# Retrieval hops moved into the batch steps, and a new order of work around the MLP, in a fused Mamba-2, memory and MLP layer

## The chip, the core and the metric

One core of a Trainium2 chip runs the whole layer in one launch. Its engines run queues of their own and meet at semaphores: TensorE (PE in the rows; PEld are its weight loads), VectorE (DVE), ScalarE (ACT), GpSimd (POOL) and SyncE (SP), which issues the DMAs here. The metric is device time in microseconds (us), lower is better.

## What is computed

The reference, cut to its steps. There are 16 batches (NB) of 256 tokens with 128 channels; batches don't depend on one another.

```python
xn = layernorm(x)                                # no affine
# recurrent branch, per batch
z, xBC, dt = split(rmsnorm(xn, norm_w) @ in_w.T) # 256, 512, 4
xBC = silu(causal_conv1d(xBC, conv_w, 4 taps) + conv_b)
h_t = h_{t-1} * exp(dt*A) + dt*xs_t * B_t        # 4 heads of 64, state 128
y   = C_t . h_t + D_param * xs
y   = rmsnorm(y * silu(z), gnorm_w) @ out_w.T
scores = sigmoid(relu(y @ scorer_w1.T) @ scorer_w2.T)
# memory: the 50 best-scored tokens over a threshold fill a pool
pool, counts = update_memory(y, scores, summ_w)  # 50 x 64
# one retrieval hop
attn = softmax(mask((y @ q_w.T) @ (pool @ k_w.T).T / 4))
retrieved = attn @ (pool @ v_w.T)
gate = sigmoid(concat([y, retrieved]) @ gate_w.T)
s = xn + y + gate * retrieved * retrieve_mask
# MLP branch with +-1 weights: 256 -> 512 -> 512 -> 128
g = silu(mlp(concat([xn, -xn])))
out = x + s * g
```

## The kernel before

**Stages of a batch.** Everything is kept for all batches in SBUF (xall, yall, yTall, gall). Each of the five engine blocks has functions named by the piece of work they issue, a function `step(b, par, half)` that calls them for b = 0 to 14 in a hand-written order, and a `last_step` for b = 15 and everything that is left. `steps` runs them. There is no planner: the order of calls is the order in each engine's queue, and a wait on a semaphore holds up all that stands behind it on that engine.

Within step b the kernel finishes the recurrence and the MLP of batch b, prepares batch b+1 (normalisation, projection, convolution, softplus of dt, the cumulative sums), projects y of batch b-1 out, scores it, and, for r = b-2 (LAG = 2), picks the 50 tokens of batch r.

**The names used below.** On TensorE: `x_by_token` (L420) opens the step; `layer1` (L511), `layer2` (L523, in quarters) and `layer3` (L535) are the MLP; `gated_T` (L466), `norm_T` (L371), `out_proj` (L477), `scores` (L429), `dt_proj` (L379), `segment` (L442, three a step), `y_T` (L483), `conv_proj` (L394), `z_proj` (L403), `cum` (L412) and `recur` (L452 to L457) serve the recurrence; `scorer` (L491), `scorer_row` (L498), `key_T` (L544), `gather` (L550) and `pool_vectors` (L555) score and pick. A hop is `logits` (L572 to L577), `attention_T` (L583) and `retrieve` (L602, L604). On ScalarE a hop has `soft_exp`, `attention_out` and `gate_tanh`; on VectorE `least`, `attention` and `retrieved`; on GpSimd `final`. `x_out` (L811) on ScalarE copies what `x_by_token` wrote and so marks the start of a step.

**GpSimd's order in a step**: `scale_x` (L1366, waits for xtok of `x_out`), `rms`, `skip_x`, `softplus` (L1386 on, some 20 short links, waits for `exp_dt` of ScalarE), `norm` (L1344 on), `keep_onehot`, `base_sum(b-3)` (L1432 to L1443, five instructions), `split_cum` (L1406 to L1411). `split_cum` gives `parts_ready`, on which SyncE's `relayout` issues four small DMAs; when they land (`rows_in`), TensorE's first `segment` of the next step may start.

**The hops.** In the kernel before no hop runs in a step. All 16 stand in `last_step`, among the work of batch 15 and then by themselves, in the order logits(i+2), attention_T(i+1), retrieve(i). `base_sum(r)` has by then put (x-normalised + y) * g + x into yall, so `final(r)` is two instructions (times gall, plus yall), and SyncE stores all 16 results after its last step. The hop's PSUM banks rotate, `pW(r)` over three and `pR(r)` over four banks, which only become free in `last_step`.

Of the kernel before, what the change touches and what calls it, by code (L numbers as in the profile page):

```python
# [34 lines left out]
LAG = 2  # L35
# [13 lines left out]
def layer_kernel(nc, x, norm_w, in_w, conv_w, conv_b, dt_bias, A_log, D_param, gnorm_w, out_w,  # L49
# [10 lines left out]
    with ctx:  # L60
# [156 lines left out]
        def pH(b):  # L217

            return (pX if b == NB - 1 else pG)[0:HID, 0:T]

        def pW(r):

            return (pA, pG, pB)[r % 3]

        def pR(r):

            return (pY, bank[1], bank[7], bank[0])[r % 4]
# [17 lines left out]
            "base_step", "base_ready", "u_kept", "fin_step", "out_ready")}  # L245
# [34 lines left out]
        def _(sp_eng):  # L280
# [49 lines left out]
            for r in range(NB):  # L330
                store(r)
# [5 lines left out]
        def _(pe):  # L337
# [69 lines left out]
            def cum(n):  # L407

                pe.wait_ge(S["a_ready"], n + 1)
                if has(n, -2):  # L410
                    pe.wait_ge(S["yT_ready"], n - 1)
# [57 lines left out]
            def out_proj(b):  # L469
# [3 lines left out]
                else:  # L473
                    pe.wait_ge(S["yT_ready"], b)
# [10 lines left out]
            def scorer(b):  # L485
                pe.wait_ge(S["yT_ready"], b + 1)
                pe.wait_ge(S["mix_ready"], 3 * b + (6 if has(b, 1) else 3))
                if not has(b, 1):
                    pe.wait_ge(S["m_ready"], b)
                    pe.wait_ge(S["vv_ready"], b)  # L490
                mm(pH(b), sw1T[:, :], yTall[:, b, :], start=True, stop=True).then_inc(S["h_done"], 1)  # L491
# [8 lines left out]
            def layer1(b, par, half):  # L500
# [57 lines left out]
            def logits(r):  # L558

                if r == 0:  # L560
                    pe.wait_ge(S["zg_ready"], NB)
                elif r == 1:
                    pe.wait_ge(S["mix_ready"], 3 * NB)
                    pe.wait_ge(S["h_ready"], NB - 1)
                elif r == 2:
                    pe.wait_ge(S["ygT_ready"], NB)
                else:
                    pe.wait_ge(S["atT_ready"], r - 2)
# [17 lines left out]
            def retrieve(r):  # L586

                pe.wait_ge(S["atT_ready"], r + 1)
                if r == 0:
                    pe.wait_ge(S["ysum_ready"], NB)  # L590
                elif r == 1:
                    pe.wait_ge(S["h2_hi_ready"], 2 * NB)
                    pe.wait_ge(S["h2_lo_ready"], 2 * NB)
                elif r == 2:
                    pe.wait_ge(S["yT_ready"], NB)
                elif r == 3:
                    pe.wait_ge(S["g_ready"], TJ * NB)
                else:
                    pe.wait_ge(S["fin0_ready"], r - 3)
# [24 lines left out]
            def step(b, par, half):  # L624
                r = b - LAG
# [14 lines left out]
                if has(r, 0):  # L640
                    key_T(r)
                conv_proj(b + 1, 1 - par, 1)
                segment(b, 1)
                layer2(b, 0, (0,))
                segment(b, 2)
                layer2(b, 0, (1,))
                if has(r, 0):
                    gather(r)
# [4 lines left out]
                if has(r, 0):  # L653
                    pool_vectors(r)
                if has(b, -1):
                    scorer(b - 1)
                layer3(b)
                recur(b)
# [3 lines left out]
            def last_step(b, par, half):  # L662

                x_by_token(b)
                gated_T(b - 1)
                scores(b)
                segment(b, 0)
                key_T(b - 2)
                out_proj(b - 1)
                layer1(b, par, 0)  # L670
                segment(b, 1)
                layer1(b, par, 1)
                gather(b - 2)
                segment(b, 2)
# [853 lines left out]
```

## Time and profile before

| | |
|---|---|
| three runs | 485.69, 482.56, 485.04 us; median 485.04 us |
| the profiled execution | 485.95 us, of which the trace's span is 484.2 us |
| mean granted TensorE clock | 0.868 of 2.4 GHz |
| busy share of the span | PE 86%, POOL 66%, DVE 66%, ACT 49% |

In the rows, a line of the timeline gives start in us from the span's start, busy us, engine, line and operation, out<-in and a count of merged instructions; square brackets hold the idle time of the engine ahead of it and what ended that. A line of a stretch gives, for each engine, busy us and the number of instructions, then the granted clock (1.00 is 2.4 GHz, 0.50 is 1.2 GHz), the DMA share and GB/s.

### The profile page before, as it was taken

How to read it: one execution, taken by the hardware profiler on the slowest of the kernel's cores; microseconds unless marked ns; L12 is line 12 of the kernel's file. 1: busy time of each engine (PE TensorE's matmuls, PEld its weight loads, DVE VectorE, ACT ScalarE, POOL GpSimd, SP SyncE). 2: the span in 40 equal slices, each digit the busy share in tenths (PEclk: the TensorE clock that was granted, in tenths of full speed). 3: DMA queues.
4: the chain of work that ended last, by engine and by line, in shares of the span. 5: the costliest groups of instructions: out<-in, count | busy, mean ns of one | idle time of the engine just before them, and what ended most of it. 6: DMA issues, size and time to landing. Idle time of an engine off the chain costs nothing. (4 is left out here: it accounts for less than half of the span.)

```text
span 484.2 us, 9112 instructions
## 1 busy us (share of the span) xinstructions
PE 418.4 (86%) x2744; PEld 302.6 (62%) x2744; DVE 317.8 (66%) x868; ACT 237.3 (49%) x659; POOL 321.9 (66%) x839
## 2 busy tenths in 40 slices
PE   2389899996999698997999699969988889999995
PEld 1256676774667575766677466747665665776673
DVE  4768888886888788896888688868864331231111
ACT  2226666654665565575565466645753423222221
POOL 5876887788868787978778886878762322322523
PEclk9999999998899998999899889989987965555555
DMA  5000000000000000000000000000000000000011
GB/s 135 14 2 13 13 1 14 13 2 13 1 13 1 14 2 12 3 13 6 8 14 2 13 1 2 1 4 1 2 2 0 2 12 12 22 22 23 22 33 32
DMA packets 14616, 6.24 MB, mean 13 GB/s; under 512 B 4036, under 2 KB 14568, under 8 KB 14568
## 3 DMA queue, kind: packets, MB, share of 16 engines
q1 hardware_dynamic: 12648, 5.64, 4.1%
q8 instruction: 22, 0.36, 0.3%
q10 hardware_dynamic: 1920, 0.02, 0.2%
q14 instruction: 26, 0.21, 0.1%
HBM read 3.36 MB, written 2.10 MB: 11 GB/s over the span
## 5 line engine op out<-in xcount | busy, mean ns | idle before, releaser
L1093 DVE SCALAR_TENSOR_TENSOR acc<-bank,cw,acc 128x253 f32<-128x253 f32 (+2 forms) x192 | 77.5, 473 | 0.0
L523 PE MATMUL bank<-h_hi,k 128*128 128x256 f16 x256 | 61.4, 281 | 1.1 <-DVE h_lo L1114 0.9
L524 PE MATMUL bank<-h_lo,k 128*128 128x256 f16 x256 | 61.3, 281 | 0.0
L800 ACT ACTIVATE h_hi<-bank 128x512 f16<-128x512 f32 x64 | 38.2, 597 | 37.4 <-PE bank L524 36.7
L1114 DVE SCALAR_TENSOR_TENSOR h_lo<-bank,h_hi 128x512 f16<-128x512 f32 x64 | 43.8, 684 | 16.7 <-ACT h_hi L800 16.7
L1452 POOL TENSOR_TENSOR fin<-fin,gall 128x256 f32<-128x256 f32 x16 | 11.6, 724 | 61.8 <-issue 50.1
L1175 DVE TENSOR_REDUCE mn<-bank 128x2 f32<-128x100 f32 x16 | 4.2, 261 | 52.8 <-PE bank L577 52.8
L1122 DVE TENSOR_TENSOR mix<-decay,bank 128x512 f32<-128x512 f32 x48 | 31.3, 679 | 9.8 <-ACT decay L806 9.8
L771 ACT ACTIVATE acc<-bank,cb_sb,cw 128x256 f32<-128x256 f32 x64 | 32.1, 561 | 10.6 <-PE bank L396 10.4
L442 PE MATMUL bank<-seg_r,seg_l 15*128 15x512 bf16 x48 | 20.2, 420 | 18.7 <-DMA seg_l<-parts 16.1
L806 ACT ACTIVATE decay<-bank 128x512 f32<-128x512 f32 x48 | 28.8, 600 | 9.2 <-PE bank L444 9.0
L602 PE MATMUL bank<-vv_all,atT 50*128 50x256 f32 x64 | 32.8, 666 | 0.0
L523 PEld LDWEIGHTS bank<-h_hi,k 128*128 128x128 f16 x256 | 26.6, 104 | 9.0 <-issue 6.0
L811 ACT ACTIVATE xtok<-bank 128x512 f32<-128x512 f32 x16 | 9.6, 598 | 43.0 <-PE bank L420 43.0
L1392 POOL TENSOR_TENSOR sp<-sp,nums 128x8 f32<-128x8 f32 x112 | 24.6, 220 | 8.8
L1393 POOL TENSOR_TENSOR sp<-sp 128x8 f32<-128x8 f32 x112 | 24.5, 219 | 8.8
L524 PEld LDWEIGHTS bank<-h_lo,k 128*128 128x128 f16 x256 | 25.8, 101 | 4.8
L879 ACT ACTIVATE gate<-bank 128x256 f32<-128x256 f32 x16 | 6.1, 384 | 44.1 <-PE bank L604 44.1
L1366 POOL TENSOR_TENSOR dtx<-xtok,dt 128x512 f32<-128x512 f32 x16 | 16.6, 1038 | 12.7 <-ACT xtok L811 9.1
L457 PE MATMUL bank<-dtx,mix 128*128 128x64 f32 x128 | 24.7, 275 | 0.0
L456 PE MATMUL bank<-dtx,mix 128*128 128x64 f32 x128 | 24.7, 275 | 0.0
L1101 DVE SCALAR_TENSOR_TENSOR xbc<-cth,acc 128x512 f32<-128x512 f32 x32 | 24.3, 759 | 0.0
(232 smaller groups left out, 1280.4 us busy)
## 6 DMA issues: line engine op xcount, KB each, us to landing
xall<-in_L_attn_x SPq DMA_DIRECT2D x16, 128.0 KB, 2.2
out<-obuf SPq DMA_DIRECT2D x16, 128.0 KB, 1.8
seg_r<-parts SPq DMA_DIRECT2D x48, 2.0 KB
inw_ld<-in_L_attn_in_w SPq DMA_DIRECT2D x1, 384.0 KB
k_ld<-in_L_ffn_k SPq DMA_DIRECT2D x1, 256.0 KB, 3.1
seg_l<-parts SPq DMA_DIRECT2D x16, 6.0 KB
outw_ld<-in_L_attn_out_w SPq DMA_DIRECT2D x1, 128.0 KB, 4.3
gatew_ld<-in_L_attn_gate_w SPq DMA_DIRECT2D x1, 128.0 KB, 3.6
```

The costliest lines, as they stand in the source:

```text
L456: mm(o, mix[:, 1, h, :], dtx[:, 0, c], start=True, stop=False)
L457: last = mm(o, mix[:, 2, h, :], dtx[:, 1, c], start=False, stop=True)
L523: mm(o, k1_16[:, k, m * P:(m + 1) * P], h1_hi[:, k, :], start=k == 0, stop=False)
L524: last = mm(o, k1_16[:, k, m * P:(m + 1) * P], h1_lo[:, k, :], start=False, stop=k == FB - 1)
L602: mm(pR(r)[:, j * 2 * D:(j + 1) * 2 * D], atT[:, r % 2, j * P:(j + 1) * P], vv_all[:, r, :], start=j == 0, stop=False)
L771: go(acc[:, c, :], src[:, i * T:(i + 1) * T], ACT.Identity, bias=cb_sb[:, c:c + 1], scale=cw[:, c, TAPS - 1:TAPS]).then_inc(S["acc_ready"], 1)
L800: go(dst[:, 2 * half:2 * half + 2, :], F[half][:, :].rearrange("p (c t) -> p c t", c=2), ACT.Relu).then_inc(S[ready], 1)
L806: go(decay[:, k, :, :], pY[:, :].rearrange("p (h t) -> p h t", h=HEADS), ACT.Exp).then_inc(S["decay_ready"], 1)
L1093: v.scalar_tensor_tensor(acc[:, c, late:], src[:, i * T:(i + 1) * T - late], cw[:, c, k:k + 1], acc[:, c, late:], ALU.mult, ALU.add).then_ ...
L1114: v.scalar_tensor_tensor(lo[:, c, :], F[half][:, :].rearrange("p (c t) -> p c t", c=2), 0.0, hi[:, c, :], ALU.max, ALU.subtract).then_inc( ...
L1122: v.tensor_tensor(mix[:, k, :, :], decay[:, k, :, :], pG[:, k * P:(k + 1) * P].unsqueeze(1).broadcast_to([P, HEADS, P]), ALU.mult).then_in ...
L1392: link(g.tensor_tensor(sp[:, 7, :], sp[:, 7, :], num(f"atanh{t}", P, W), ALU.add))
```

## The change

LAG is replaced by PICK = 2, ATTEND = 3 and BLEND = 4. In step b the picking still works on batch b-2; the hop of batch b-3 runs its first half (logits, softmax, attention_T), and the hop of batch b-4 its second half (retrieve, gate, retrieved, final, and the store on SyncE). `last_step` keeps retrieve(11) and the hops 12 to 15. The hop's banks in a step are bank 4 (pG) for logits and bank 1 (which is also F[1] of the MLP) for retrieve, so `layer1(b, 1)` waits for `fin0_ready` of batch b-4 and moves behind `conv_proj(b+1, 0)`. `scorer` gets a place of its own in bank 7 and moves up between the quarters of `layer2`. `recur(b)` comes ahead of `layer3(b)`; on VectorE `gated` and `z_gate` come ahead of `mlp_out`. On GpSimd `base_sum` shrinks to three instructions and stands behind `split_cum`; `final` grows to three and stands ahead of `split_cum`.

```diff
-LAG = 2
+PICK, ATTEND, BLEND = 2, 3, 4
 def pW(r):
-    return (pA, pG, pB)[r % 3]
+    return {NB - 3: pA, NB - 1: pB}.get(r, pG)
 def pR(r):
-    return (pY, bank[1], bank[7], bank[0])[r % 4]
+    return {NB - 3: bank[0], NB - 2: pY}.get(r, bank[1])
...
 # SyncE, step
     if has(b, 1):
         relayout(b + 1)
+    if has(b, -BLEND):
+        store(b - BLEND)
...
 # TensorE
 def scorer(b):
     pe.wait_ge(S["yT_ready"], b + 1)
-    pe.wait_ge(S["mix_ready"], 3 * b + (6 if has(b, 1) else 3))
...
-    mm(pH(b), sw1T[:, :], yTall[:, b, :], start=True, stop=True).then_inc(S["h_done"], 1)
+    mm(bank[7][0:HID, T:2 * T], sw1T[:, :], yTall[:, b, :], start=True, stop=True).then_inc(S["h_done"], 1)
 # layer1, half 1
         pe.wait_ge(S["h2_lo_ready"], 2 * b)
+        if has(b, -BLEND):
+            pe.wait_ge(S["fin0_ready"], b - BLEND + 1)
 # step
     x_by_token(b)
     layer1(b, par, 0)
-    layer1(b, par, 1)
     if has(b, -1):
         gated_T(b - 1)
     norm_T(b + 1)
+    if has(b, -BLEND):
+        retrieve(b - BLEND)
     if has(b, -1):
         out_proj(b - 1)
...
     conv_proj(b + 1, 1 - par, 0)
+    layer1(b, par, 1)
     key_T(b - PICK)
...
     layer2(b, 0, (0,))
+    if has(b, -1):
+        scorer(b - 1)
     segment(b, 2)
...
     cum(b + 1)
+    if has(b, -ATTEND):
+        logits(b - ATTEND)
     pool_vectors(b - PICK)
-    if has(b, -1):
-        scorer(b - 1)
-    layer3(b)
     recur(b)
+    layer3(b)
+    if has(b, -ATTEND):
+        attention_T(b - ATTEND)
     if has(b, -1):
         scorer_row(b - 1)
...
 # ScalarE, step
+    hidden_high(b, 0, 0)
     gated_T_out(b - 1)
-    hidden_high(b, 0, 0)
     xT_high(b + 1, 1 - par)
+    mean_score(b - PICK)
+    gate_tanh(b - BLEND)
     y_out(b - 1)
-    mean_score(r)
-    hidden_high(b, 0, 1)
     exp_dt(b + 1)
     decay_exp(b, 0)
+    y_T_out(b - 1)
     conv_start(b + 1, 0)
+    hidden_high(b, 0, 1)
     conv_start(b + 1, 1)
     decay_exp(b, 1)
...
+    soft_exp(b - ATTEND)
+    conv_tanh(b + 1, 1)
     mlp_tanh(b)
-    conv_tanh(b + 1, 1)
+    attention_out(b - ATTEND)
...
 # VectorE, step
     dt_raw(b + 1)
+    retrieved(b - BLEND)
...
     conv_silu(b + 1, 0)
+    least(b - ATTEND)
+    gated(b)
+    attention(b - ATTEND)
+    z_gate(b + 1)
     mlp_out(b)
-    gated(b)
-    z_gate(b + 1)
     normed(b + 2)
     conv_silu(b + 1, 1)
...
 # GpSimd
 def base_sum(r):
...
     for j in range(TJ):
         g.tensor_scalar(o[:, j, :], xall[:, r, j, :], norms[:, 0, r, j:j + 1], norms[:, 1, r, j:j + 1], ALU.mult, ALU.add)
-    g.tensor_tensor(o, o, u, ALU.add)
-    g.tensor_tensor(o, o, gall[:, r, :, :], ALU.mult)
-    g.tensor_tensor(u, o, xall[:, r, :, :], ALU.add)      # u_kept
+    g.tensor_tensor(o, o, yall[:, r, :, :], ALU.add)      # base_ready
 def final(r):
...
-    g.tensor_tensor(o, fin0[:, r % 2, :, :], gall[:, r, :, :], ALU.mult)
-    g.tensor_tensor(obuf[:, r % 2, :, :], o, yall[:, r, :, :], ALU.add)
+    g.tensor_tensor(o, fin0[:, r % 2, :, :], base[:, r % 2, :, :], ALU.add)
+    g.tensor_tensor(o, o, gall[:, r, :, :], ALU.mult)
+    g.tensor_tensor(obuf[:, r % 2, :, :], o, xall[:, r, :, :], ALU.add)
 # step
     keep_onehot(b - PICK)
-    base_sum(r - 1)
+    final(b - BLEND)
     split_cum(b + 1)
+    base_sum(b - ATTEND)
```

The last steps are written anew on all engines. TensorE's after the change:

```python
x_by_token(b); gated_T(b-1); layer1(b, par, 0); scores(b); segment(b, 0)
retrieve(b-4); out_proj(b-1); key_T(b-2); segment(b, 1); y_T(b-1)
layer1(b, par, 1); segment(b, 2); scorer(b-1); layer2(b, 0, (0,)); gather(b-2)
recur(b); logits(b-3); layer2(b, 0, (1,)); pool_vectors(b-2); gated_T(b)
layer2(b, 1, (0,)); scorer_row(b-1); out_proj(b); attention_T(b-3); layer2(b, 1, (1,))
logits(b-2); y_T(b); layer3(b); key_T(b-1); scorer(b); retrieve(b-3); attention_T(b-2)
gather(b-1); pool_vectors(b-1); scorer_row(b); retrieve(b-2); logits(b-1); key_T(b)
gather(b); attention_T(b-1); pool_vectors(b); logits(b); retrieve(b-1); attention_T(b); retrieve(b)
```

## Rows read from the trace of the kernel before

**Rows 1.** Stretches: one step, the next step, and 20 us of hops at the end.
```profile
89.46:109.45 19.99, 18.95 (x153) 14.22 (x153) 17.57 (x48) 13.06 (x35) 15.22 (x44) 1.00 0.03 8
109.45:135.53 26.08, 21.95 (x153) 15.35 (x153) 18.21 (x48) 13.22 (x35) 21.05 (x52) 0.87 0.02 7
420.00:440.00 20.00, 20.00 (x76) 14.63 (x75) 5.86 (x23) 5.47 (x24) 4.79 (x8) 0.50 0.06 20
```

**Rows 2.** Timeline of ScalarE: xtok of step 4 and of the last step, 15.
```profile
109.95 0.60 ACT L811 ACTIVATE xtok<-bank 128x512 f32<-128x512 f32 x1 [2.75 <-PE bank L420]
357.57 0.60 ACT L811 ACTIVATE xtok<-bank 128x512 f32<-128x512 f32 x1 [2.75 <-PE bank L420]
```

**Rows 3.** Timeline of GpSimd and TensorE in step 4: end of split_cum, first segment.
```profile
112.20 1.07 POOL L1411 TENSOR_TENSOR parts<-cres,parts 4x256 bf16<-4x256 f32 x1
...
117.70 0.60 PE L442 MATMUL bank<-seg_r,seg_l 15*128 15x512 bf16 x1 [3.26 <-DMA seg_l<-parts]
```

**Rows 4.** Timeline of GpSimd through step 10, to the start of step 11.
```profile
247.74 1.04 POOL L1366 TENSOR_TENSOR dtx<-xtok,dt 128x512 f32<-128x512 f32 x1 [0.70 <-issue]
...
252.31 0.20 POOL L1386 TENSOR_TENSOR sp<-sp,nums 128x8 f32<-128x8 f32 x1 [0.51 <-ACT sp L762]
...
263.96 0.91 POOL L1432 TENSOR_SCALAR base<-xall,norms 128x128 f32<-128x128 f32 x2
...
267.76 0.67 POOL L1406 TENSOR_TENSOR cres<-craw,parts 4x256 f32<-4x256 f32 x1
...
270.29 1.03 POOL L1366 TENSOR_TENSOR dtx<-xtok,dt 128x512 f32<-128x512 f32 x1
```

**Rows 5.** Timeline of TensorE: hops and picking in the tail at clock 0.50.
```profile
401.59 1.03 PE L491 MATMUL bank<-yTall,sw1T 128*32 128x256 f32 x2 [0.75 <-ACT vv_all L859]
...
409.07 0.28 PE L572 MATMUL bank<-one_row,big_row 1*128 1x100 bf16 x1
...
410.42 1.09 PE L583 MATMUL bank<-ident,at 128*50 128x128 f32 x4
411.44 2.07 PE L602 MATMUL bank<-vv_all,atT 50*128 50x256 f32 x4
...
414.60 0.26 PE L572 MATMUL bank<-one_row,big_row 1*128 1x100 bf16 x1
...
431.19 0.97 PE L550 MATMUL bank<-onehot,yall 128*128 128x50 f32 x4
```

**Rows 6.** Timeline of TensorE, end of step 10 and start of step 11.
```profile
262.01 0.23 PE L535 MATMUL bank<-k,h_hi 128*128 128x128 f16 x1
...
262.92 1.06 PE L452 MATMUL bank<-dtx,mix 128*128 128x64 f32 x8
...
265.69 0.69 PE L498 MATMUL bank<-hsc,sw_bc 32*128 32x256 f32 x2
...
269.25 0.44 PE L371 MATMUL bank<-ident,xn 128*128 128x128 f32 x2 [0.88 <-DVE xn L1062]
```

**Rows 7.** Timeline of VectorE: end of step 10, and choose(15) in the tail.
```profile
265.80 0.69 DVE L1128 TENSOR_TENSOR ysum<-bank,xD 128x512 f32<-128x512 f32 x1 [1.03 <-PE bank L457]
...
267.93 1.27 DVE L1062 TENSOR_SCALAR xn<-xall,lt 128x128 f32<-128x128 f32 x2
...
428.75 0.15 DVE L1155 COPY keyc<-bank 128x2 f32<-128x2 f32 x1
```

**Rows 8.** The page's costliest groups on ScalarE: busy us, mean ns | idle before, releaser.
```profile
L800 ACT ACTIVATE h_hi<-bank 128x512 f16<-128x512 f32 x64 | 38.2, 597 | 37.4 <-PE bank L524 36.7
L771 ACT ACTIVATE acc<-bank,cb_sb,cw 128x256 f32<-128x256 f32 x64 | 32.1, 561 | 10.6 <-PE bank L396 10.4
```

**Rows 9.** Groups by line on GpSimd: the last instruction of base_sum.
```profile
L1443 POOL TENSOR_TENSOR yall<-base,xall 128x256 f32<-128x256 f32 x16 | 14.2, 888 | 1.3
```

**Rows 10.** Timeline: GpSimd's last instruction of the kernel.
```profile
481.17 0.72 POOL L1456 TENSOR_TENSOR obuf<-fin,yall 128x256 f32<-128x256 f32 x1
```

**Rows 11.** Timeline of TensorE early in the last step.
```profile
359.94 1.18 PE L429 MATMUL bank<-xbc 128*128 128x256 f32 x2 [1.00 <-DVE xbc L1101]
```

More of the change, by code:

```diff
@@ L327, in step @@
                     relayout(b + 1)
+                if has(b, -BLEND):
+                    store(b - BLEND)
             steps(step, step)
-            for r in range(NB):
+            for r in range(NB - BLEND, NB):
                 store(r)
@@ L639, in step @@
                 conv_proj(b + 1, 1 - par, 0)
-                if has(r, 0):
-                    key_T(r)
+                layer1(b, par, 1)
+                if has(b, -PICK):
+                    key_T(b - PICK)
                 conv_proj(b + 1, 1 - par, 1)
@@ L644, in step @@
                 layer2(b, 0, (0,))
+                if has(b, -1):
+                    scorer(b - 1)
                 segment(b, 2)
                 layer2(b, 0, (1,))
-                if has(r, 0):
-                    gather(r)
+                if has(b, -PICK):
+                    gather(b - PICK)
                 layer2(b, 1, (0,))
@@ L652, in step @@
                 cum(b + 1)
-                if has(r, 0):
-                    pool_vectors(r)
-                if has(b, -1):
-                    scorer(b - 1)
+                if has(b, -ATTEND):
+                    logits(b - ATTEND)
+                if has(b, -PICK):
+                    pool_vectors(b - PICK)
+                recur(b)
                 layer3(b)
-                recur(b)
+                if has(b, -ATTEND):
+                    attention_T(b - ATTEND)
                 if has(b, -1):
@@ L665, in last_step @@
                 gated_T(b - 1)
+                layer1(b, par, 0)
                 scores(b)
                 segment(b, 0)
+                retrieve(b - 4)
+                out_proj(b - 1)
                 key_T(b - 2)
-                out_proj(b - 1)
-                layer1(b, par, 0)
                 segment(b, 1)
+                y_T(b - 1)
                 layer1(b, par, 1)
+                segment(b, 2)
+                scorer(b - 1)
+                layer2(b, 0, (0,))
                 gather(b - 2)
-                segment(b, 2)
-                y_T(b - 1)
-                layer2(b, 0, (0,))
+                recur(b)
+                logits(b - 3)
+                layer2(b, 0, (1,))
                 pool_vectors(b - 2)
-                recur(b)
-                scorer(b - 1)
-                layer2(b, 0, (1,))
-                logits(0)
                 gated_T(b)
@@ L1224, in step @@
                 dt_raw(b + 1)
+                if has(b, -BLEND):
+                    retrieved(b - BLEND)
                 if has(b, 2):
@@ L1234, in step @@
                 hidden_low(b, 0, 1)
-                if has(r, 0):
-                    choose(r)
+                if has(b, -PICK):
+                    choose(b - PICK)
                 conv(b + 1, 0)
-                hidden_low(b, 1, 0)
                 mixing(b, 1)
                 mixing(b, 2)
+                hidden_low(b, 1, 0)
                 hidden_low(b, 1, 1)
@@ L1252, in last_step @@
                 keys(b - 2)
+                hidden_low(b, 0, 0)
                 mixing(b, 0)
-                hidden_low(b, 0, 0)
+                retrieved(b - 4)
                 choose(b - 2)
@@ L1259, in last_step @@
                 gated(b)
+                least(b - 3)
                 hidden_low(b, 1, 0)
[L1261 removed]
+                attention(b - 3)
                 keys(b - 1)
                 hidden_low(b, 1, 1)
[L1264 to L1265 removed]
+                least(b - 2)
+                mlp_out(b)
                 choose(b - 1)
[L1267 to L1285 removed]
+                attention(b - 2)
+                keys(b)
+                retrieved(b - 3)
+                least(b - 1)
+                choose(b)
+                attention(b - 1)
+                retrieved(b - 2)
+                least(b)
+                attention(b)
+                retrieved(b - 1)
+                retrieved(b)
             steps(step, last_step)
```

249 lines of the change are left out of this document (92 added, 157 removed).

## The prediction

> **What bounds the kernel now.** I read the stretches first, then the starts of the steps, then each engine's own order in one step. Two regimes show. In the tail (the third of [rows 1]) TensorE is busy for 20.00 of 20 us at clock 0.50 while the others are busy for 6 us at most: hops by themselves are bound by TensorE, at 1.2 GHz. One hop takes 414.60 - 409.07 = 5.53 us there, of which logits 1.35, attention_T 1.02 and retrieve 3.16 [rows 5].
>
> In the steps the bound alternates. From xtok of step 4 to xtok of step 15 there are eleven steps in 357.57 - 109.95 = 247.62 us, 22.51 us each [rows 2]. Yet a clean step is 19.99 us at clock 1.00, and the next one takes 26.08 us at 0.87 [rows 1]. What happens between them [rows 3]: GpSimd ends split_cum at 113.27, the rows for `segment` land 4.4 us later, and TensorE, which waited 3.26 us for them, then issues at the lower clock (0.60 us for that matmul). GpSimd is the engine that is late: its own loop, dtx to dtx, takes 270.29 - 247.74 = 22.55 us, with a wait of 0.51 us for ScalarE's `exp_dt` in it [rows 4]. So GpSimd sets 22.5 us a step, TensorE needs 20.0, and TensorE's waits cost it the clock now and then.
>
> **Part 1: eleven hops and a half leave the tail.** The stretch from xtok(15) to the end of the span is 484.2 - 357.57 = 126.6 us and holds all 16 hops. Retrieve(11) and hops 12 to 15 stay, so twelve logits, attention_T and retrieve, less one retrieve, go; I count twelve whole hops, because retrieve(11) now stands among batch 15's own work, where TensorE waited for other engines (1.00 us [rows 11] is one such place). 12 x 5.53 = 66.4 us. Something comes back, since the removed hops covered the picking of batches 14 and 15: `choose` from keyc to gather is 431.19 - 428.75 = 2.44 us [rows 5, 7], TensorE's wait of 0.75 us for the vectors [rows 5] occurs some three times (2.3, an estimate), and the closing `final` has a third instruction of 0.72 us [rows 10]: 5.5 us. Tail after: 126.6 - 66.4 + 5.5 = 65.7 us. Bounds: 61 if all of it stays covered; 72 if the last step loses the clock from its start (the first scores matmul took 1.18 us [rows 11], so it may) and every round trip shows.
>
> **Part 2: each step takes on a hop, on TensorE.** At clock 1.00 I take half the tail's price, 5.53 / 2 = 2.77 us. Starting from 19.99, the new order adds and removes waits:
> - layer3 (262.92 - 262.01 = 0.91 us) now follows recur (265.69 - 262.92 = 2.77 us) [rows 6]. VectorE's `gated` had sat idle for 1.03 us for recur [rows 7], so it starts earlier against the step's end. But `attention_T`, put behind layer3, waits for VectorE's ysum and yg (0.69 us each) and the division behind them (about 0.45, an estimate from the 0.69 of a tile five times as wide): 1.8 us after recur, of which layer3 covers 0.91. TensorE idles some 0.95 us. Queued behind it are scorer_row and the next x_by_token, so the next step starts that much later.
> - `norm_T` waited 0.88 us for xn [rows 6]. TensorE now gets there about 0.7 us later against VectorE, even with half of layer1 moved behind it: -0.7.
> - layer2 needs the second half of h1. Its `hidden_high` (0.60 us) now stands behind two conv_starts (2 x 0.56) on ScalarE [rows 8], and hidden_low behind it: about +0.7 us, less 0.25 that `segment(b, 2)` no longer waits, since scorer stands ahead of it.
>
> Sum: 19.99 + 2.77 + 0.95 - 0.7 + 0.7 - 0.25 = 23.5 us. `retrieved`, which frees bank 1 for layer1's second half, comes some 0.5 us ahead of that layer by the same order, so that wait costs nothing; if VectorE is late there, conv_proj's second half, key_T and segment(b, 1) queue behind it.
>
> **Part 3: GpSimd.** `base_sum` is 267.76 - 263.96 = 3.80 us for five instructions, 0.76 each [rows 4]. Six stand in their place (three and three): +0.76, so 23.3 us. ScalarE puts hidden_high behind `exp_dt` and only gate_tanh ahead, so the 0.51 us wait can shrink to nothing: 22.8 to 23.3. VectorE slows GpSimd at places: L1443 takes 0.888 us in the mean [rows 9] against the 0.72 of a like instruction in the quiet tail [rows 10]; that is already in the 0.76. `split_cum` now stands behind three instructions instead of five, some 1.5 us earlier, and `base_sum` runs behind it while the rows travel. The 4.4 us from split_cum to segment [rows 3] so end earlier in GpSimd's loop, and TensorE's waits for rows, and the clock lost with them, should mostly go.
>
> **Part 4: the rest of it.** The stores cost nothing: SyncE issues relayout(b+1) first, which waits for split_cum, and GpSimd has run final(b-4) ahead of that, so `out_ready` has come when the store is reached; load_x of the next step is behind it, four steps ahead of its use. If the cover goes, the next relayout is late by the store. ScalarE (13.06 us busy) and VectorE (17.57) [rows 1] take on a hop's share, which in the tail is at most 5.47 and 5.86 us for the 3.6 hops in 20 us, so 1.5 and 1.6 us: inside 23 us.
>
> **Sum.** GpSimd 23.1, TensorE 23.5, nearly level; I take 23.4 us a step. Steps 0 to 2 have no hop but the new order: with the 0.95 and 0.7 in it partly filled, 0.3 us each, 0.9. Step 3 has logits and attention_T and their wait: 1.2 + 0.8 = 2.0. So xtok(4) comes at 109.95 + 2.9 = 112.85; eleven steps later it is 112.85 + 257.4 = 370.25; with the tail 435.95 us of span. Around its span the profiled execution spends 485.95 - 484.2 = 1.75 us: 437.7. The median of the three runs is 0.91 us under the profiled execution, so I predict 436.8, rounded 437 us.
>
> **What TensorE's clock may do.** The tail has it at 0.50 while busy all the time [rows 1]. In the last step it fell behind an idle piece of 1.00 us and some f32 transposes [rows 11]; in the clean step a wait of 0.88 us left it at 1.00. The Trainium skill, "TensorE: Matmul & The Clock Gate", Part 1, says that the low level is the default and that sustained activity releases it; by that the packed hops of the tail would run at 2.4 GHz. The trace disagrees (20.00 us busy of 20 at 0.50). By that rule the kept hops would cost half, which is the second rival below.
>
> **Rivals.**
> - *The engines mesh better.* GpSimd's loop stays at 22.5 (the wait for exp_dt gone, dilation less), TensorE's three new waits vanish, and picking stays covered: 112.85 + 11 x 22.5 + 60.2 = 420.6, so about 421. For it: VectorE has slack, 1.03 us ahead of gated. Against: every idle piece removed is one I can name, so are the ones added. 0.12.
> - *The closing hops run at the higher clock*, because little but them and f16 work of batch 15 precedes them: four hops at 2.77 instead of 5.53, 11 us less: 426 us. Against: [rows 1], where nothing brought the clock back. 0.04.
> - *The clock falls in the steps.* The new order makes long stretches of f32 work around the step's end (logits, pool_vectors, recur, then a wait, attention_T, scorer_row, x_by_token). The step that fell to 0.87 spent 0.26 x 26.08 = 6.8 us at half, 3.4 us lost. One such fall in every other step adds 19 us: 456; in every step 37 us: 474. For it: the fall in the last step [rows 11]. 0.12, mostly at the lower end.
> - *The hops don't hide*: each step grows by the whole 5.53 that leaves the tail (28.0 us a step). 112.85 + 308 + 65.7 gives 487: no change. It needs TensorE at half clock through each hop plus the named waits. 0.02.
> - *Slower.* TensorE stays at 1.2 GHz through most of each step. It decides from 4.4 us more a step (48 us over eleven), that is 8.8 us at half clock in each. At half clock throughout, TensorE's 18.95 + 2.77 us of work would be 43 us a step and the kernel over 650 us. For it: the tail never recovered. Against: the f16 layers remain in each step, and steps with 3.26 us of waiting recovered. 0.04.
>
> **How the numbers follow.** My forecast holds 0.66 of the chance, with 426 to 448 as its own range (a step between 22.8 and 23.9, a tail of 61 to 72). The range must leave out two in ten: it reaches down to the first rival's 421 and up to the fall in every other step, 456. Runs before spread over 3.1 us, 0.6%, so 1% is about what can be told from no change. Faster by over 1% are all cases but the last two: 0.94; within 1%: 0.02; slower: 0.04.
>
> **What would show each step.** In the trace after: xtok(4) near 112.9 and xtok(15) near 370; steps alike, with clock 1.00, in place of the alternation; hop matmuls in a step at half their tail durations; TensorE idle 0.9 us ahead of attention_T, released by VectorE's division, and 0.7 us ahead of layer2, released by h_lo; `segment` no longer waiting for the DMA by more than 1 us; GpSimd's dtx to dtx at 23 us; five retrieves behind xtok(15), the last some 6 us ahead of the end. I am wrong if steps fall below a clock of 0.9, if one of the steps' waits is over 2 us, or if the tail is off 66 us by more than 6.

## The result, and the profile after

The changed kernel takes 461.02 us (median of 456.51, 463.39, 458.66 and 472.63); the kernel before took 485.37 us in the runs beside it. Two of the four executions (463.39 and 472.63 us) count as slow, being over 1.5% above the fastest, and the ratio here and the medians and ratios below leave such executions out: for the changed kernel 457.59 us, ratio 0.942, 95% interval [0.931, 0.954]. That is 28 us less (24 by the median of all four), where 48 were predicted. The profiled execution is the one of 456.51 us, with a span of 454.8 us and a mean granted clock of 0.936 (before: 0.868).

The starts of the steps of after, ScalarE's `xtok` in steps 4 and 15, to be read against [rows 2]:

```profile
118.25 0.60 ACT L786 ACTIVATE xtok<-bank 128x512 f32<-128x512 f32 x1 [0.83 <-PE bank L418]
395.81 0.60 ACT L786 ACTIVATE xtok<-bank 128x512 f32<-128x512 f32 x1 [0.84 <-PE bank L418]
```

So the span falls into 118.25 us up to step 4 (predicted 112.85), 277.56 us for eleven steps (predicted 257.4) and 59.0 us behind xtok(15) (predicted 65.7). The eleven, from xtok to xtok: 24.26, 24.26, 24.26, 24.27, 27.11, 24.40, 26.73, 27.23, 24.26, 27.10 and 23.68. The stretches of after, as [rows 1]: a clean step, the next one, which lost the clock, and the end of the kernel in two pieces (columns: us; PE, PEld, DVE, ACT, POOL busy with instructions; granted clock; DMA share; GB/s):

```profile
190.34:214.60 24.26, 21.66 (x171) 16.38 (x170) 18.63 (x54) 14.50 (x41) 18.28 (x50) 1.00 0.05 13
214.60:241.70 27.10, 24.77 (x171) 18.65 (x170) 18.61 (x54) 14.60 (x41) 18.27 (x50) 0.87 0.04 11
395.20:425.00 29.80, 25.92 (x177) 19.06 (x177) 13.61 (x41) 14.32 (x46) 10.27 (x19) 0.94 0.02 6
425.00:455.00 30.00, 20.10 (x67) 13.28 (x66) 5.01 (x20) 5.66 (x22) 12.10 (x19) 0.53 0.06 18
```

The first 29.8 us of the last step in the kernel before, for comparison:

```profile
357.60:387.40 29.80, 24.34 (x151) 17.37 (x151) 12.09 (x31) 12.81 (x41) 11.24 (x19) 0.83 0.00 1
```

TensorE of after through step 5 (142.51 to 166.77), every wait of over 0.2 us in a clean step, against [rows 6]; then a wait in steps 1 and 2 that before did not have (in step 3 it is 1.14 us):

```profile
143.25 0.63 PE L464 MATMUL bank<-ident,yg 128*128 128x128 f32 x4 [0.34 <-ACT xtok L786]
151.40 0.27 PE L519 MATMUL bank<-h_hi,k 128*128 128x256 f16 x1 [0.69 <-DVE h_lo L1088]
164.88 0.64 PE L578 MATMUL bank<-ident,at 128*50 128x128 f32 x4 [1.56 <-DVE at L1158]
```
```profile
53.77 0.27 PE L507 MATMUL bank<-xT_hi,k 128*128 128x256 f16 x1 [1.92 <-DVE gall L1116]
74.04 0.27 PE L507 MATMUL bank<-xT_hi,k 128*128 128x256 f16 x1 [1.46 <-DVE gall L1116]
```

A clean step is TensorE's row and nothing else: 21.66 us busy + 0.34 + 0.69 + 1.56 = 24.25 of 24.26 us. The hop in it takes 21.66 - 18.95 = 2.71 us. What the 1.56 us at `attention_T` consist of stands on VectorE and GpSimd of after, at the same time; [rows 7] has ysum of before, and its wait for recur was 1.03 us:

```profile
162.46 0.69 DVE L1102 TENSOR_TENSOR ysum<-bank,xD 128x512 f32<-128x512 f32 x1 [1.37 <-PE bank L455]
163.18 0.97 DVE L1107 TENSOR_TENSOR yg<-ysum,zg 128x512 f32<-128x512 f32 x1
164.08 0.15 DVE L1154 RECIPROCAL rec<-sm 128x2 f32<-128x2 f32 x1
164.26 0.56 DVE L1158 TENSOR_TENSOR at<-ex,rec 128x100 f32<-128x100 f32 x1
```
```profile
148.27 0.20 POOL L1359 TENSOR_TENSOR sp<-sp,nums 128x8 f32<-128x8 f32 x1 [1.55 <-ACT sp L737]
...
163.00 0.60 POOL L1381 TENSOR_TENSOR parts<-cres,nums 4x256 bf16<-4x256 f32 x1
163.75 0.93 POOL L1384 TENSOR_TENSOR parts<-cres,parts 4x256 bf16<-4x256 f32 x1
164.67 0.90 POOL L1405 TENSOR_SCALAR base<-xall,norms 128x128 f32<-128x128 f32 x2
...
167.50 1.04 POOL L1339 TENSOR_TENSOR dtx<-xtok,dt 128x512 f32<-128x512 f32 x1 [1.12 <-issue]
```

From ysum's start to attention_T's are 2.42 us, and layer3 covers 0.86 of them. GpSimd runs `split_cum` and `base_sum` beside it. And GpSimd, late in before [rows 3, 4], now has time: it waits 1.12 us ahead of dtx, and 1.55 us for exp_dt earlier in the step (L1359). `segment` has no wait for its rows any more.

Last, where in the longer step the clock fell: the stretch around attention_T's wait, which ended at 213.41, and the 7 us behind it.

```profile
211.50:215.20 3.70, 2.13 (x18) 1.44 (x15) 3.60 (x10) 1.00 (x3) 3.15 (x5) 1.00 0.03 6
215.20:222.20 7.00, 6.92 (x28) 5.27 (x26) 2.65 (x7) 3.48 (x11) 3.32 (x5) 0.51 0.13 39
```

### The profile page after: what moved, and what is told of

It is laid out like the page before. It is cut to its first block, busy times and chain, and to the rows that moved or that the text cites. A ratio compares the mean times of both kernels' runs of the same rounds, so it can differ in the third digit from the quotient of the medians.

```text
span 454.8 us, 9074 instructions
## 1 busy us (share of the span) xinstructions
PE 384.9 (85%) x2744; PEld 285.4 (63%) x2744; DVE 310.8 (68%) x868; ACT 236.8 (52%) x659; POOL 301.7 (66%) x823
## 4 chain that ended last, share of the span: by engine, by line
PE 67%; DVE 13%; ACT 9%; issue 6%; POOL 3%; DMA 1%; POOLq 0%; DVEq 0%; ACTq 0%
PE bank L519 7%; PE bank L520 6%; PE bank L595 5%; ACT acc L746 3%; PE bank L450 3%; PE bank L455 3%; PE bank L597 3%; DVE h_lo L1088 3%; PE bank L454 3%; PE bank L578 3%; DVE ysum L1102 2%; PE bank L442 2%; PE bank L464 2%; PE bank L440 2%; PE bank L492 2%
## 5 line engine op out<-in xcount | busy, mean ns | idle before, releaser
L519 PE MATMUL bank<-h_hi,k 128*128 128x256 f16 x256 | 58.4, 272 | 10.8 <-DVE h_lo L1088 10.8
L520 PE MATMUL bank<-h_lo,k 128*128 128x256 f16 x256 | 58.4, 272 | 0.0
L1339 POOL TENSOR_TENSOR dtx<-xtok,dt 128x512 f32<-128x512 f32 x16 | 16.8, 1051 | 27.9 <-issue 20.2
L1365 POOL TENSOR_TENSOR sp<-sp,nums 128x8 f32<-128x8 f32 x112 | 24.4, 218 | 8.8
L578 PE MATMUL bank<-ident,at 128*50 128x128 f32 x64 | 11.5, 309 | 19.8 <-DVE at L1158 19.8
L1102 DVE TENSOR_TENSOR ysum<-bank,xD 128x512 f32<-128x512 f32 x16 | 11.1, 691 | 20.8 <-PE bank L455 20.8
L752 ACT ACTIVATE cth<-acc 128x512 f32<-128x512 f32 x32 | 20.0, 624 | 9.1 <-DVE acc L1067 9.1
L595 PE MATMUL bank<-vv_all,atT 50*128 50x256 f32 x64 | 24.1, 510 | 0.5 <-ACT atT L848 0.5
L1359 POOL TENSOR_TENSOR sp<-sp,nums 128x8 f32<-128x8 f32 x16 | 3.2, 200 | 31.1 <-ACT sp L737 31.1
L1075 DVE SCALAR_TENSOR_TENSOR xbc<-cth,acc 128x512 f32<-128x512 f32 x32 | 22.3, 698 | 0.0
L1047 DVE SCALAR_TENSOR_TENSOR raw<-bank,dtb_bc 128x8 f32<-128x8 f32 x16 | 2.6, 166 | 28.8 <-PE bank L379 28.7
```

Of the source, the lines that this page charges most:

```text
L519: mm(o, k1_16[:, k, m * P:(m + 1) * P], h1_hi[:, k, :], start=k == 0, stop=False)
L520: last = mm(o, k1_16[:, k, m * P:(m + 1) * P], h1_lo[:, k, :], start=False, stop=k == FB - 1)
L578: last = mm(pW(r)[0:POOL, P + j * P:P + (j + 1) * P], at[:, r % 2, j, :], ident[:, :], start=True, stop=True)
L595: mm(pR(r)[:, j * 2 * D:(j + 1) * 2 * D], atT[:, r % 2, j * P:(j + 1) * P], vv_all[:, r, :], start=j == 0, stop=False)
```

## The experiments

All are compared with the kernel before, in executions on the same chip; between chips its median was 485.09 to 487.18 us, so differences of a few us between two experiments are rough. "Falls" are steps of the eleven that are 2 us or more over the clean one in the profiled execution. "After" is the changed kernel.

### What the two swaps are worth: e2_layer3_first and e3_order_alone

The first takes one swap back from after (TensorE):

```diff
-                recur(b)
                 layer3(b)
+                recur(b)
```

> layer3 ahead of recur again on TensorE, the rest as in the changed kernel: one part of the change undone. Theory A: the division then comes 0.9 us later against attention_T, its wait grows from 1.56 to about 2.5 us, a clean step is 25.2 us, more of them fall: 465 to 475 us. Rival B: no change in the step, 24.3 us, within 1% of the changed kernel.

Measured: 491.43 us, ratio 1.008 [1.003, 1.013]. TensorE at the end of two steps:

```profile
206.43 1.09 PE L578 MATMUL bank<-ident,at 128*50 128x128 f32 x4 [2.17 <-DVE at L1158]
...
233.69 1.09 PE L578 MATMUL bank<-ident,at 128*50 128x128 f32 x4 [2.17 <-DVE at L1158]
```

The wait is 2.17 us and attention_T already runs at the low clock (1.09 us in place of 0.64). All eleven steps take 27.0 to 27.4 us, and the whole gain of the change is gone, where 465 to 475 us were expected: the wait grew by less than expected (about 2.5), but every step fell. So layer3 in that gap decides whether a hop in the step pays.

The second makes the two swaps alone, in the kernel before, with all hops still at the end:

```diff
-                layer3(b)
                 recur(b)
+                layer3(b)
...
-                mlp_out(b)
                 gated(b)
                 z_gate(b + 1)
+                mlp_out(b)
```

> The kernel before with only the two swaps of the order: recur ahead of layer3 on TensorE, gated and z_gate ahead of mlp_out on VectorE; no hop in a step. If the swaps cost what steps 0 to 3 of the changed kernel show (layer1 waits 1.1 to 1.9 us for gall), each of the steps 0 to 3 is about 1 us longer than before and later steps, bound by GpSimd, about the same: 486 to 492 us. If the swaps are of use by themselves (yg earlier), steps fall to 19.5 us and the whole to about 480 us.

Measured: 490.77 us, ratio 1.008 [1.004, 1.012]. TensorE at the start of a step:

```profile
231.62 0.27 PE L511 MATMUL bank<-xT_hi,k 128*128 128x256 f16 x1 [1.68 <-DVE gall L1142]
```

By itself the new order brings nothing; it costs 0.8%, clear of the noise but small, as expected (486 to 492 us). `layer1`, early in the step, waits for `mlp_out`, since gall is read from the bank that layer1 writes, and VectorE now has gated and z_gate ahead of it. So the swaps don't pay without the hops, and their price (gall) is one that the prediction did not name.

### The wait ahead of attention_T: e1, e8 and e11

e1_division_first puts the division ahead of gated on VectorE:

```diff
-                gated(b)
                 if has(b, -ATTEND):
                     attention(b - ATTEND)
+                gated(b)
```

> VectorE's attention(b-3) stands ahead of gated(b) instead of behind it; nothing else is changed against the changed kernel. Theory A (the step is set by TensorE, and attention_T's wait of 1.56 us for the division is both its longest idle piece and what drops the clock): that wait goes, layer1's wait for gall takes 0.3 to 0.7 us in its place, a clean step is 23.0 to 23.4 us instead of 24.26, no step falls under clock 0.95, 434 us in all. Rival B (another loop of about 24 us, GpSimd's or the relayout's, stands right behind): the clean step stays at 24.0 or more and the wait turns up at segment or at norm_T; over 450 us. Rival C (the long f32 stretches drop the clock, not the wait): clean steps at 23.2 but four of eleven still fall to 0.87, about 445 us.

Measured: 441.98 us, ratio 0.906 [0.903, 0.910]; clean steps of 23.6 to 23.9 us, one fall: between theory A's 434 us and rival C's 445. TensorE in one step:

```profile
140.97 0.27 PE L507 MATMUL bank<-xT_hi,k 128*128 128x256 f16 x1 [0.98 <-DVE gall L1116]
142.44 0.44 PE L369 MATMUL bank<-ident,xn 128*128 128x128 f32 x2 [0.43 <-DVE xn L1036]
```

attention_T's 1.56 us are gone, but 0.98 and 0.43 us stand in their place, for VectorE instructions that had followed the division. The step gained 0.4 us, not 1.1: VectorE's row behind recur is what is late, and the division was only its first customer. In the profiled executions the eleven steps are 12.1 us shorter than after's; 0.4 a step makes 4 of them, and most of the rest is three falls fewer.

e8_base_sum_first leaves VectorE alone and changes what GpSimd runs beside it:

```diff
-                split_cum(b + 1)
                 if has(b, -ATTEND):
                     base_sum(b - ATTEND)
+                split_cum(b + 1)
```

> The changed kernel with base_sum(b-3) ahead of split_cum again, as before; split_cum comes 1.7 us later. If GpSimd no longer bounds the step (in the trace after, rows issued at 164.7 are used at 171.66, with some 2.6 us to spare), the clean step stays at 24.26 +-0.1 and the time within 1% of the changed kernel's 461. If the place behind split_cum is what freed the steps from GpSimd, segment waits 1 us or more for the rows again and clean steps are 25 us or more, over 468 us.

Measured: 448.31 us, ratio 0.922 [0.918, 0.926], no fall, clean steps of 24.0 us. VectorE, GpSimd and TensorE at the end of a step of it:

```profile
211.30 0.69 DVE L1107 TENSOR_TENSOR yg<-ysum,zg 128x512 f32<-128x512 f32 x1
...
211.37 1.20 POOL L1409 TENSOR_TENSOR base<-base,yall 128x256 f32<-128x256 f32 x1
...
212.75 0.64 PE L578 MATMUL bank<-ident,at 128*50 128x128 f32 x4 [1.31 <-DVE at L1158]
```

The same yg takes 0.69 us here and 0.97 in after, and now GpSimd's instruction beside it is the long one (1.20; in after base's sum took 0.72). That is 0.25 us less of waiting a step, 2.8 us over eleven, and the median is 9 us under after's, which neither side of the expectation had: no step is 2 us over the clean one any more. Segment still had its rows in time, so GpSimd has the slack.

e11_wait_filled asks whether it is the idle piece that costs the clock. `layer3` issues each half's matmuls twice, the second time from the start:

```diff
                     for k in range(FB):
                         mm(o, h2_hi[:, k, t], k2_16[:, k, :], start=k == 0, stop=False)
+                        mm(o, h2_lo[:, k, t], k2_16[:, k, :], start=False, stop=k == FB - 1)
+                    for k in range(FB):
+                        mm(o, h2_hi[:, k, t], k2_16[:, k, :], start=k == 0, stop=False)
                         last = mm(o, h2_lo[:, k, t], ...)
```

> The changed kernel with one edit: layer3 issues its matmuls of each half twice, the second time from the start (nothing in the output changes), so TensorE has some 0.9 us more of f16 work ahead of attention_T and stands idle there for about 0.65 us instead of 1.56. The step's length can't gain by it: attention_T still has to wait for the same division. Theory A (the idle piece ahead of attention_T is what costs the clock): falls go, all eleven steps of 24.2 to 24.4 us at clock 1.00; 118 + 11 x 24.3 + 59 = 444 us of span, 441 to 449 in the median. Theory B (the falls come from the f32 stretches around the step's end, whatever the wait): four or more steps still fall, and the time stays at 455 to 470.

Measured: 446.52 us (444.64 to 446.98), ratio 0.920 [0.916, 0.924]. TensorE's wait and one step of it:

```profile
213.30 0.64 PE L581 MATMUL bank<-ident,at 128*50 128x128 f32 x4 [0.68 <-DVE at L1161]
```
```profile
191.10:215.36 24.26, 22.55 (x189) 17.26 (x186) 18.62 (x53) 14.50 (x42) 18.28 (x49) 1.00 0.05 13
```

The kernel does 0.89 us more of useless work a step and is 11 us faster than after. Ten of its steps take 24.25 to 24.33 us, the length of after's clean step, and the last 23.68; none falls. The mean granted clock of its four executions is 0.941 to 0.968, against 0.929 and 0.936 in after. This is what theory A expected, and theory B is out: the same f32 work, and none of the steps fell. The wait costs its length, and beyond that the clock, and the second can be had back by filling it. What e11 can't separate is the shorter idle piece from the f16 work that fills it; e8 adds no work on TensorE, waits 0.25 us less and has no fall either.

### VectorE's row behind recur: e4, e5, e6, e7 and e12

e4_division_and_mlp_first is e1 with `mlp_out` ahead of `z_gate`:

```diff
-                gated(b)
                 if has(b, -ATTEND):
                     attention(b - ATTEND)
-                z_gate(b + 1)
+                gated(b)
                 mlp_out(b)
+                z_gate(b + 1)
```

> As e1_division_first, and mlp_out also ahead of z_gate on VectorE, so that bank 0 comes free 0.6 us earlier for layer1. Theory A: the wait for gall that replaces attention_T's goes too; clean step 22.5 to 22.9 us, steps 1 to 3 about 0.6 us shorter than in the changed kernel, 425 to 430 us. Rival B: as for e1, 24 us a step. Rival C: clean steps at 22.7, some still fall, 437 us.

Measured: 438.61 us, ratio 0.899 [0.895, 0.903]; clean steps of 23.92 us, no fall. TensorE:

```profile
236.86 0.27 PE L507 MATMUL bank<-xT_hi,k 128*128 128x256 f16 x1 [0.58 <-DVE gall L1116]
238.76 0.44 PE L369 MATMUL bank<-ident,xn 128*128 128x128 f32 x2 [0.87 <-DVE xn L1036]
```

0.40 us went from gall and 0.44 came to xn: the step is where e1 had it, and the 22.5 to 22.9 us expected are missed.

e5_xn_early is e4 with `normed(b + 2)`, whose input is ready long before, ahead of all of this:

```diff
+                if has(b, 2):
+                    normed(b + 2)
                 if has(b, -ATTEND):
                     attention(b - ATTEND)
                 gated(b)
                 mlp_out(b)
                 z_gate(b + 1)
-                if has(b, 2):
-                    normed(b + 2)
```

> As e4_division_and_mlp_first, and normed(b+2) on VectorE moved ahead of the division and gated, into the 1.4 us in which VectorE waits for recur. Theory A2 (what holds TensorE now is VectorE's row of work behind recur: gated, mlp_out, z_gate, xn): the wait of 0.87 us for xn goes, the wait for gall grows by up to 0.4 us, a clean step is 23.2 to 23.5 us instead of 23.92, about 432 us. Rival D (the sum of TensorE's waits is held up by a loop through GpSimd or ScalarE): step stays at 23.9.

Measured: 432.05 us, ratio 0.890 [0.889, 0.892]; clean steps of 23.03 us. This time the wait went for good. In e4 VectorE stands idle for 0.74 us until ScalarE's `ex` lets the division start; here the late row's xn fills that:

```profile
233.01 0.17 DVE L1154 RECIPROCAL rec<-sm 128x2 f32<-128x2 f32 x1 [0.74 <-ACT ex L841]
...
234.37 1.00 DVE L1107 TENSOR_TENSOR yg<-ysum,zg 128x512 f32<-128x512 f32 x1
```
```profile
205.00 1.39 DVE L1036 TENSOR_SCALAR xn<-xall,lt 128x128 f32<-128x128 f32 x2
...
207.68 0.69 DVE L1107 TENSOR_TENSOR yg<-ysum,zg 128x512 f32<-128x512 f32 x1
```

The first fence is VectorE of e4, the second of e5; yg, at another phase against GpSimd, is also back at 0.69 us. What TensorE still waits for in a step is gall (0.77 us) and h_lo (0.69).

e6_h_high_early is e5 with ScalarE's second `hidden_high` ahead of a `conv_start`:

```diff
-                conv_start(b + 1, 0)
                 hidden_high(b, 0, 1)
+                conv_start(b + 1, 0)
```

> As e5_xn_early, and on ScalarE hidden_high(b,0,1) ahead of conv_start(b+1,0), which takes away what the 0.69 us wait of layer2 for h_lo is put down to. If that queue is the cause: layer2's wait falls to 0.2 us or less and the step by 0.4 to 0.6 us against e5, about 426 us. If mixing or hidden_low on VectorE is the cause, the wait stays.

Measured: 431.93 us, ratio 0.890 [0.888, 0.892]; clean steps of 22.97 us, two falls. TensorE:

```profile
196.05 0.27 PE L519 MATMUL bank<-h_hi,k 128*128 128x256 f16 x1 [0.21 <-DVE h_lo L1088]
...
208.18 0.64 PE L578 MATMUL bank<-ident,at 128*50 128x128 f32 x4 [0.21 <-DVE at L1158]
...
210.94 0.27 PE L507 MATMUL bank<-xT_hi,k 128*128 128x256 f16 x1 [0.91 <-DVE gall L1116]
```

ScalarE's queue was the cause of layer2's wait (0.69 to 0.21), as the prediction said. But TensorE, earlier by that, meets other waits: 0.21 us for the division and 0.14 more for gall. The step gained 0.06 us of the 0.4 to 0.6 expected.

e7_layer1_late is e6 with layer1's first half behind `norm_T`, and the two instructions that make xT ahead of the hidden layer's on ScalarE and VectorE:

```diff
-                layer1(b, par, 0)
                 gated_T(b)
                 norm_T(b + 1)
+                layer1(b, par, 0)
```

> As e6_h_high_early, and layer1's first half behind norm_T on TensorE (with ScalarE's and VectorE's parts of it behind gated_T_out and xT_low), so that nothing waits for gall right at the step's start. Theory A2: the wait for gall goes, gated_T waits for xtok about 0.3 to 0.7 us in its place, step 22.3 to 22.8 us, 420 to 424 us. Rival D: no gain against e6, or the clock falls since f32 work then stands together at the step's start.

Measured: 429.20 us, ratio 0.885 [0.882, 0.888], the lowest median of all (e9, with the same ratio, can't be told from it); clean steps of 23.17 us, no fall among the eleven. TensorE:

```profile
208.99 0.63 PE L464 MATMUL bank<-ident,yg 128*128 128x128 f32 x4 [0.78 <-ACT xtok L786]
```

gated_T, now at once behind x_by_token, waits 0.78 us for xtok, where layer1 had waited for gall and covered that. The step did not get shorter (the 420 to 424 us expected are missed); in the profiled executions the time came from the two falls that are missing.

e12_layer1_late_base_sum_first is e7 with e8's edit on GpSimd:

> e7_layer1_late with base_sum ahead of split_cum on GpSimd as well. Theory A (with the division ahead of gated nothing on TensorE waits for a VectorE instruction that GpSimd lengthens): attention_T has only 0.21 us left to gain, so 0 to 2 us less, 427 to 430 us. Theory B (the waits for xtok and gall are VectorE's and ScalarE's row, and shorter instructions beside GpSimd shift it whole): the step goes from 23.2 to 22.8 or less and the time to 424 or less. Slower than 431 only if segment waits for its rows again.

Measured: 435.76 us, ratio 0.897 [0.892, 0.902]: slower than e7, which neither theory expected, and with no wait of segment. Clean steps take 23.28 us and two fall, which is most of the difference. VectorE of e7 and then of e12, in like steps:

```profile
206.94 0.69 DVE L1107 TENSOR_TENSOR yg<-ysum,zg 128x512 f32<-128x512 f32 x1
...
209.49 0.94 DVE L1075 SCALAR_TENSOR_TENSOR xbc<-cth,acc 128x512 f32<-128x512 f32 x1
```
```profile
206.46 1.04 DVE L1107 TENSOR_TENSOR yg<-ysum,zg 128x512 f32<-128x512 f32 x1
...
209.33 1.73 DVE L1075 SCALAR_TENSOR_TENSOR xbc<-cth,acc 128x512 f32<-128x512 f32 x1
```

The order on GpSimd that spared yg in e8 lengthens yg and xbc here, because VectorE's row has another phase. An order on one of these two engines has no price of its own.

### GpSimd's share: e9 and e10

Both move base_sum's two normalising instructions to ScalarE, as `base_norm` (Identity with scale and bias) ahead of `soft_exp`, and take them off GpSimd in the steps (the last four batches keep them there); e9 in e7, e10 in after:

```diff
+                base_norm(b - ATTEND)
                 soft_exp(b - ATTEND)
...
-                for j in range(TJ):
-                    g.tensor_scalar(o[:, j, :], xall[:, r, j, :], ...)
...
```

> As e7_layer1_late, and base_sum's two tensor_scalar instructions (0.9 us a step on GpSimd) are done by ScalarE, in its idle time ahead of soft_exp. In e6 and e7 the step stayed at 23.0 to 23.2 us while waits of TensorE were taken away, and GpSimd waited for nothing but 1.2 us inside softplus. Theory E (behind VectorE's row of work, GpSimd's loop is the next bound, at 23.0): the step falls to 22.2 to 22.6 us, near TensorE's 21.7 us of work, about 421 us. Rival F (the bound at 23 is VectorE's or ScalarE's): the step stays at 23.0 or above, 428 us or more.

> The changed kernel with the same relief of GpSimd and nothing else. If TensorE's wait for the division bounds the step of the changed kernel, and GpSimd has over 2 us to spare there, the clean step stays between 24.0 and 24.3 us (a little less where base_sum ran beside VectorE's yg and division) and the time between 448 and 462 us. If GpSimd bounds it, the clean step falls by 0.9 us to 23.4.

Measured: e9 430.88 us, ratio 0.885 [0.880, 0.891]; e10 465.04 us, ratio 0.959 [0.952, 0.965], above the 448 to 462 us expected. A wait of GpSimd and a clean step of TensorE in e9, and TensorE in e10:

```profile
191.94 0.20 POOL L1367 TENSOR_TENSOR sp<-sp,nums 128x8 f32<-128x8 f32 x1 [1.86 <-ACT sp L737]
```
```profile
187.40:210.57 23.17, 21.64 (x171) 16.27 (x170) 20.13 (x53) 15.51 (x44) 18.05 (x48) 1.00 0.05 14
```
```profile
189.63 0.64 PE L578 MATMUL bank<-ident,at 128*50 128x128 f32 x4 [1.60 <-DVE at L1166]
```

Relieved, GpSimd only waits longer, and neither kernel gained: e9 keeps e7's step, e10 keeps after's wait and has six falls in place of four. GpSimd doesn't set the step in either kernel. The step of e9 is TensorE's 21.64 us busy, waits for xtok (0.78), the division (0.24) and h_lo (0.22), and 0.29 us in shorter pieces.

### Falls against waits

| kernel | waits of TensorE around the step's end, us | falls in eleven steps | median, us |
|---|---|---|---|
| e2 | 2.17 at | 11 | 491.43 |
| e10 | 1.60 at, 0.34 xtok | 6 | 465.04 |
| after | 1.56 at, 0.34 xtok | 4 | 457.59 |
| e8 | 1.31 at, 0.34 xtok | 0 | 448.31 |
| e1 | 0.98 gall, 0.43 xn | 1 | 441.98 |
| e6 | 0.21 at, 0.91 gall | 2 | 431.93 |
| e4 | 0.58 gall, 0.87 xn | 0 | 438.61 |
| e12 | 0.78 xtok, 0.42 zg | 2 | 435.76 |
| e5 | 0.77 gall | 0 | 432.05 |
| e11 | 0.68 at, 0.34 xtok | 0 | 446.52 |
| e7 | 0.23 at, 0.78 xtok | 0 | 429.20 |
| e9 | 0.24 at, 0.78 xtok | 0 | 430.88 |

With waits of over 1.5 us steps fall often, with shorter ones seldom or never, in one profiled execution each; e8 (1.31 us, no fall) and e6 and e12 (under 1 us, two falls) don't line up. The falls of e1, e6 and e12 too start right behind the waits around the step's start. What follows the wait differs: in e6 it is f16 work of layer1, behind 0.91 us for gall that ended at 138.78 (a stretch of e6):

```profile
138.90:145.10 6.20, 6.20 (x25) 5.00 (x24) 2.94 (x7) 2.61 (x8) 4.37 (x6) 0.52 0.17 47
```

Why one step falls and the next, with the same waits to 0.01 us, doesn't, stays open.

## Why the prediction was right or wrong

The direction was right, and 461 us lies 5 us above the range (457.59 lies 1.6 above). In the profiled execution, the fastest of the four, the span is 18.8 us over the sum: +5.4 to step 4, +20.2 in the eleven steps, -6.7 behind them. The prediction's step that failed is the price of TensorE's wait for the division: its length was put too small, and its cost in clock was left out of the sum. Two of the signs that it named for being wrong came: steps below a clock of 0.9 (0.87), and a tail off 66 us by more than 6 (59.0).

**Where the gain went: Part 2, the 0.95 us at attention_T.** Measured 1.56. Its mechanism was right (released by the division, layer3 as cover, scorer_row and x_by_token queued behind), its size was not: yg was put at 0.69 us and takes 0.97; the division, with its reciprocal, was put at 0.45 and takes from 164.08 to 164.82, 0.74. Both run beside GpSimd's split_cum and base_sum; in the last two batches of after they take 0.69 and 0.26 to 0.34. The prediction had GpSimd slowed by VectorE [rows 9, 10], and did not ask what GpSimd does to VectorE at that place. Beside this, the new 0.34 us for xtok was not forecast. The other terms hold: the hop 2.71 (2.77 predicted), h_lo 0.69 (0.7), norm_T's wait gone, segment's gone. The clean step is so 24.26 us in place of 23.4, or 9.5 us over eleven.

**The clock.** The other 10.7 us of the eleven steps are falls: 277.56 - 11 x 24.26. The prediction weighed these as a rival (one in every other step, 456 us, chance in all 0.12) and put their cause in the long f32 stretches. That rival is what the time looks like, 4 falls of some 2.8 us each instead of 3.4; but e11 keeps all the f32 work, fills part of the wait, and has no falls; e2 is the same step with 2.17 us and falls every time. So at this place the wait brings the falls; e6 and e12 show that it is not the whole rule. That f32 work has to follow is not shown: in before the clock fell behind 3.26 us ahead of a bf16 `segment` [rows 3]. The prediction's own statement that a wait of 0.88 us left the clock at 1.00 was taken as harmless for 0.95 us. At 1.56 it no longer held. (The 0.88 us of [rows 6] stand in a step that fell 6 us later, behind 3.20 us for `segment`; in the clean step of [rows 1] the same wait is 0.79 us, and `segment(b, 2)`'s 0.25 us is 0.21.)

The Trainium skill, "TensorE: Matmul & The Clock Gate", Part 1, tells that idle gaps between groups of matmuls make the clock fall and come back. e11 agrees as to the idle time. That sustained work releases the clock, as the same part says, is not borne out at the kernel's end: in before TensorE was busy for 20.00 of 20 us at 0.50 [rows 1], and in after it stays at 0.53, busy for 20.10 of 30 us.

**Steps 0 to 3.** Predicted +2.9 us by xtok(4), measured 118.25 - 109.95 = +8.3. "0.3 us each" was mis-sized and lacked a term: layer1 waits 1.92, 1.46 and 1.14 us for gall in steps 1, 2 and 3, because `mlp_out` was moved back behind gated and z_gate while layer1 kept its place. The prediction costed what the swap does for gated, not what is queued behind it; e3 shows the term by itself (1.68 us). Step 3, at 24.06 us, also has the long wait for the division (1.51 us). And some 1.4 us are likely no part of the change. In step 0 of after TensorE's f16 matmuls of 256 columns take 0.42 us, as in a fall (0.42 at 139.12 in e6), until 41 us; in e8, whose step 0 has the same work, they take 0.27 from 37.2 us on, and the step takes 16.61 us in place of 18.01 (TensorE of after, then of e8):

```profile
40.77 0.42 PE L393 MATMUL bank<-xT_lo,wt_hi 128*128 128x256 f16 x1
41.68 0.27 PE L519 MATMUL bank<-h_hi,k 128*128 128x256 f16 x1
```
```profile
37.23 0.27 PE L392 MATMUL bank<-xT_hi,wt_hi 128*128 128x256 f16 x1
```

**GpSimd.** Predicted 22.8 to 23.3 us a step, nearly level with TensorE. It waits 1.55 + 1.12 us in a step of 24.26, so its own work is at most 21.6. e9 and e10 show that it binds neither. That segment no longer waits for its rows came as said, but split_cum's place ahead of base_sum was not needed for it (in e8 it stands behind, and segment has its rows), and it had a cost that the prediction did not see: it put GpSimd's work beside yg.

**The tail.** Predicted 65.7 us, measured 59.0, below the lower bound of 61 too. The last step kept more of the clock: 0.94 over its first 29.8 us, where the kernel before had 0.83 in the same piece. That is worth some 3.3 us (29.8 x 0.11, an estimate); what the other 3.4 are stays open. The closing hops run at the low clock (0.53), as forecast: the second rival (2.77 us a hop there) is out.

**The rivals.** Better meshing (421) is not what after does, but what it lacks is order: e5 to e7 reach 429 to 432 with the same operations. That hops don't hide is out (2.71 us a step, not 5.53). Slower needed a low clock through 8.8 us of each step; e2 comes near it, with a step of 27.30 us at a clock of 0.88.

**What stays open**: which steps fall, and why e6 with waits of under 1 us has two falls and e7 none; and why TensorE's own time in e7's step is 21.85 us where e6 has 21.63.

## What to carry to other kernels

Where work is moved to fill an engine, add up the whole row of the engine that must release it, from the event to the last instruction needed, with the durations that it has beside its new neighbours; then ask of every instruction pushed back in that row who waits for it. A wait on TensorE can cost more than its length (here 4 of 11 steps lost the clock with 1.56 us, all with 2.17): cover it first (here by instructions whose inputs were ready, as normed in e5), and count a swap that only passes the wait on as nothing. Of two kernels with the same clean step (after and e11), the one with the shorter wait kept the clock.

## What the runs showed of the hardware

The same VectorE instruction with two inputs in SBUF (yg) takes 0.69 us or, in the rows above, 0.97 to 1.04, and xbc 0.94 or 1.73, by what GpSimd runs beside it; in e8 yg is short and GpSimd's instruction takes 1.20 us in place of 0.72. ysum and z_gate, with one input from PSUM, stay at 0.67 to 0.69 us in every run. The Trainium skill, "SBUF — State Buffer", section "Who interferes with whom", says that a VectorE instruction with two inputs in SBUF contends with GpSimd's reads, and that issue order decides who is held up; the rows agree: in e8 yg starts first (211.30, GpSimd 211.37) and GpSimd's instruction is long, in after GpSimd's starts first (163.00, yg 163.18) and yg is.

That more work made a kernel faster (e11: 0.89 us of useless matmuls a step, 11 us less) was expected of one theory only, and is the clearest sign of what a wait cost here.
